# A graph network with routed feed-forward layers in one launch: fewer fetches, a turned copy of x as an input, split stores and an earlier start of the experts

## Chip, cores and metric

One core of a Trainium2 chip runs the whole program in one launch. The metric is the device time in microseconds (us), as the median of several runs.

## What is computed

Four layers over 6250 nodes of 256 features, each added to its input, all behind a layer norm:

```python
x = x + _L0_gnn_ref(_layernorm(x), src, dst, edge_weight, W, b)          # segment_sum(x[src] * weight, dst) @ W.T + b
x = x + _L0_ffn_ref(_layernorm(x)[None], ...)[0]                         # the better half of the nodes by a router: gelu FFN
x = x + _L1_gnn_ref(_layernorm(x), edge_weight1, ..., src, dst, edge_type_16)  # per-relation weight and gate, segment_sum, relu
x = x + _L1_ffn_ref(_layernorm(x)[None], ...)[0]                         # top 2 of 8 experts: gelu(x @ W1[e] + b1[e]) @ W2[e] + b2[e]
```

There are 100000 edges, sorted by destination, and 16 relations.

## The kernel before

The nodes lie reversed in 49 windows of 128 (`WINDOWS`), padded to 50 tiles (`TILES`). The program runs as a row of blocks; a block begins when every engine is through the one before it.

**Prelude** (`prelude`, block at L271). It makes the first table, norm(x) times the first graph weight, in 49 tiles of 128 rows, and the tables of numbers that order the gathers. SyncE loads x tile by tile into `acc` in five pieces (`X_CUTS`, L279). TensorE turns each tile with two transposes (L534), ScalarE copies the turned tile out of PSUM (`copy`, L319), TensorE multiplies it with the centred weight (`product`, L542, four PSUM banks, so a product waits for the row four tiles earlier), and ScalarE scales the product by the reciprocal root of the variance and writes it to `row` (`high`, L327), which SyncE stores (L286). VectorE computes the variances (L383), then the roots in three parts (`ROOTS`: tiles below 5, below 20, below 49; L390 to L407), then the step tables (L449 to L522). For the step tables it waits for small matmuls that stand at fixed places between TensorE's tiles: after tile 26 (L585, waited for at L471), after tile 28 (L589), and at tiles 32, 36, 40 and 44 (`fields`, L560).

**First gather** (`gather`, L758 and L830). POOL issues 784 indirect fetches (`EDGE_ROWS`), each of 128 rows of the table, into a ring of 32 tiles. SyncE counts what has arrived in batches of eight (`arrive`, L703) and tells POOL when ring places are free (`release`, L711). VectorE makes a weighted one-hot matrix for each step (L775, L778), TensorE multiplies (L830), ScalarE moves each finished window out (L853), and the feed-forward layer of finished windows (`Depth`) is woven in. 100000 edges fill 782 tiles (`EDGE_TILES`); the last two of the 784 hold padding alone. `late` runs the work of the last windows: each turn loads its number from a table and branches on it.

**Choose**, then **table1** (L1340 on): the second table, 16 relations wide. Each of 49 row blocks is stored with one 2 MB transfer (`store`, L1350).

**Second gather** (the same function) with the routing scores woven in, then **Place**, which sorts the nodes by expert.

**Experts** (`experts`, block at L1843). 56 places of 256 nodes each. POOL fetches the rows of a place (`fetch`, L1859 copies the indices, L1863 twice); TensorE turns them (`turn`, L1999), ScalarE copies them out (`copy`, L1962); TensorE's first matmuls (`up`, L2015 to L2017) go to ScalarE's gelu (L1971); VectorE splits the result in two fp16 halves (`split`, L1904, L1906); TensorE's second matmuls (`down`, L2030 to L2034) go to VectorE (`result`, L1930 to L1941), and POOL adds the result into the output with two indirect transfers (`add`, L1878). Two of these must not overlap, so each waits for the transfer before it (semaphore `added`). POOL runs `fetch(n + 4)` and then `add(n)` in a loop of 52 places, and four more adds. In `add`, the wait on `added` comes first, then the copy of the target numbers (L1870), then the waits for that copy and for the result:

```python
core.hold(pool, "pool", added, 16 * (SUBS * n + 1))
pool.sem_inc(y_free, 1)
pool.tensor_copy(to[b][:, :], ...).then_inc(to_done, 1)
core.hold(pool, "pool", to_done, n + 1)
core.hold(pool, "pool", y_done, SUBS * (n + 1 + AHEAD))
```

Of the kernel before, what the change touches and what calls it, by code (L numbers as in the profile page):

```python
# [26 lines left out]
F32 = mybir.dt.float32  # L27
# [6 lines left out]
P = 128  # L34
# [34 lines left out]
TILE_BATCHES = EDGE_ROWS // BATCH  # L69

# [139 lines left out]
def prelude(core, t, dram, free, spare, load):  # L210
# [24 lines left out]
    edges = spare.sb("step_edges", [P, STEP_CHUNKS * FIELDS * P], I32)  # L235
    local = w.sb("step_local", [P, STEP_CHUNKS * P], F32)
    types = spare.sb("edge_types", [P, EDGE_ROWS], I32)

    ROWS_AHEAD = 4
    xT = [spare.sb(f"t0_xT{b}", [P, D], F32) for b in range(2)]  # L240
    row = [spare.sb(f"t0_row{c}", [P, 2 * D], F32) for c in range(ROWS_AHEAD)]
    w0, w0c = w.sb("t0_w0", [P, KC * D], F32), spare.sb("t0_w0_centred", [P, KC * D], F32)
# [3 lines left out]
    x_loaded = [core.sem(f"x_loaded{k}") for k in range(len(X_CUTS) - 1)]  # L246
# [5 lines left out]
    turn_done, xT_done, mm_done, row_done, side_clear = core.sems(  # L252
        "t0_turn_done", "t0_xT_done", "t0_mm_done", "t0_row_done", "t0_side_clear")
    stored = [core.sem(f"t0_stored{c}") for c in range(ROWS_AHEAD)]
    psT = core.bank[0:2]
# [8 lines left out]
    FILL_AT = (32, 36, 40, 44)  # L264
    SLOT_AT = scan_a if (ENDS - 1).bit_length() % 2 == 0 else scan_b
# [5 lines left out]
    with nc.Block() as block:  # L271

        @block.sync
        def _(sp):
            acc = t["acc"][:, :].rearrange("p (n d) -> p n d", d=D)
# [4 lines left out]
            sp.dma_start(t["idx0"][:, :], dram["src_cols"]).then_inc(consts_loaded, 16)  # L280
            sp.dma_start(types[:, :], dram["type_cols"]).then_inc(consts_loaded, 16)
# [7 lines left out]
            for q in range(4):  # L289
                store(q)  # L290
            for name in ("b0", "wr", "b2_0"):
                sp.dma_start(t[name][:, :], dram[name].partition_broadcast(P)).then_inc(consts_loaded, 16)
# [19 lines left out]
        def _(act):  # L312
            act.dma_start(last[:, :], dram["dst_last"].partition_broadcast(WINDOWS - 1)).then_inc(dst_loaded, 16)

            def copy(n):
                act.wait_ge(turn_done, n + 1)
                if n >= 2:
                    act.wait_ge(mm_done, n - 1)
                nc.scalar.activation(xT[n % 2][:, :], psT[n % 2][:, 0:D], ACT.Copy).then_inc(xT_done, 1)  # L319
# [16 lines left out]
            def tiles(a, b):  # L336
                for n in range(a, b):
                    if n + 2 < WINDOWS:
                        copy(n + 2)
# [1834 lines left out]
```

## Time and profile before

| | |
|---|---|
| three runs | 4017.45 us median, 4015.58 to 4022.16 |
| the profiled execution | 4015.78 us, of which the span is 4013.0 |
| mean granted TensorE clock | 0.817 of full speed |
| busy of the span | TensorE 69%, POOL 47%, VectorE 43%, ScalarE 18% |

The stages in the span, by the first instructions of their blocks: prelude to 80 us, first gather to about 1545, Choose to about 1583, table1 to 2126, second gather to 3283, Place to 3338, experts to the end at 4013. A timeline row gives the start and the duration in us, the engine, the line with its operation and tiles, the number of instructions that the row joins, and in brackets how long the engine was idle before it and what ended that.

### The profile page before, as it was taken

To read this page: it belongs to the slowest core of one execution; us is meant where nothing else is said; L and a number is where in the kernel's file an instruction comes from. 1 tells how busy PE (TensorE), PEld (TensorE's weight loads), DVE (VectorE), ACT (ScalarE), POOL (GpSimd) and SP (SyncE) were. 2 spreads that over 40 slices of the span, in tenths; PEclk is the share of its full clock that TensorE was granted. 3 is DMA by queue.
4 is the path that set the end of the run, shared out by engine and by line. 5 is a ranking of instruction groups with operands and counts; after the bars stand their busy time and mean duration, and the time that the engine had idled before them with its cause. 6 is when DMAs were issued, how large, how long until landed. Compare 5 with 4: busy or idle time off the path is not lost. (4 is left out here: it accounts for less than half of the span.)

```text
span 4013.0 us, 59949 instructions
## 1 busy us (share of the span) xinstructions
PE 2776.8 (69%) x14271; PEld 2021.9 (50%) x14272; DVE 1734.3 (43%) x5663; ACT 721.9 (18%) x1906; POOL 1867.0 (47%) x1923
## 2 busy tenths in 40 slices
PE   7566666676766666999994555545454437999997
PEld 5455555555655554444442444434343325776775
DVE  6233333333332335555542444444444445554554
ACT  4011111111001001333330010000000004333332
POOL 2554554554554551000005666666666633555554
PEclk9687877877777877999996777777676767999999
DMA  6222222222222222444444444444444444222222
GB/s 205 82 77 68 81 78 68 79 77 72 79 75 72 87 73 72 202 189 194 198 195 139 134 133 136 135 131 135 133 123 133 134 164 114 47 46 46 46 47 36
DMA packets 175348, 434.58 MB, mean 108 GB/s; under 512 B 41728, under 2 KB 103808, under 8 KB 168864
## 3 DMA queue, kind: packets, MB, share of 16 engines
q0 software_dynamic: 97264, 236.73, 22.7%
q1 hardware_dynamic: 56992, 183.78, 11.9%
q10 hardware_dynamic: 21008, 13.24, 1.1%
q14 instruction: 67, 0.55, 0.0%
q8 instruction: 17, 0.28, 0.0%
HBM read 275.57 MB, written 158.04 MB: 108 GB/s over the span
## 5 line engine op out<-in xcount | busy, mean ns | idle before, releaser
L758 POOL DMA_INDIRECT g_msg<-table,idx x1568 | 1514.8, 966 | 1107.6 <-SPq L711 613.4
L830 PE MATMUL psum<-g_msg,g_hot 128*128 x3328 | 1009.3, 469 | 579.7 <-issue 377.8
L830 PEld LDWEIGHTS psum<-g_msg,g_hot 128*128 128x128 f32 x3328 | 782.5, 241 | 807.9 <-issue 669.1
L1050 PE MATMUL psum<-f_xT,w 128*128 128x128 f32 x1600 | 280.8, 314 | 303.4 <-issue 301.9
L778 DVE TENSOR_SCALAR g_hot<-iota,g_cols 128x128 f32<-128x128 f32 x1664 | 449.3, 361 | 66.9 <-issue 46.2
L1050 PEld LDWEIGHTS psum<-f_xT,w 128*128 128x128 f32 x1600 | 247.8, 223 | 329.4 <-issue 326.5
L1878 POOL DMA_INDIRECT out<-ex_y,ex_to x112 | 205.1, 1832 | 246.9 <-DMA out<-ex_y,ex_to 163.8
L1568 PE MATMUL psum<-wrel_halves,t_xhi 128*128 128x512 f16 x784 | 298.0, 380 | 1.9 <-DVE t_row L1449 1.9
L1569 PE MATMUL psum<-wrel_halves,t_xhi 128*128 128x512 f16 x784 | 298.0, 380 | 0.0
L1570 PE MATMUL psum<-wrel_halves,t_xlo 128*128 128x512 f16 x784 | 297.8, 380 | 0.0
L1016 ACT ACTIVATE f_g<-psum,b 128x128 f32<-128x128 f32 x400 | 108.5, 382 | 1008.0 <-PE psum L1050 669.4
L752 POOL MEMSET g_origin<- 128x256 f32 x1 | 0.3, 312 | 603.9 <-POOLq L1340 603.9
L1449 DVE TENSOR_SCALAR t_row<-psum,t_gate 128x256 f32<-128x256 f32 x392 | 171.3, 479 | 233.6 <-PE psum L1570 231.6
L2030 PE MATMUL psum<-w,ex_ghi 128*128 x784 | 259.9, 382 | 6.9 <-DVE ex_y L1941 6.5
L2015 PE MATMUL psum<-ex_xT,w 128*128 128x256 f16 x896 | 245.6, 274 | 10.9 <-issue 8.4
L775 DVE COPY g_cols<-step_cols 128x16 f32 x208 | 40.7, 196 | 483.8 <-remote 339.5
L1971 ACT ACTIVATE ex_g<-psum,b 128x256 f32<-128x256 f32 x448 | 172.8, 484 | 404.8 <-DVE ex_glo L1906 318.7
L2016 PE MATMUL psum<-ex_xT,w 128*128 128x256 f16 x896 | 245.2, 274 | 0.0
L2017 PE MATMUL psum<-ex_xT,w 128*128 128x256 f16 x896 | 245.2, 274 | 0.0
L981 DVE TENSOR_TENSOR side<-psum,b 128x256 f32 (+1 forms) x52 | 22.1, 424 | 514.2 <-ACT f_xT L1010 505.4
L2031 PE MATMUL psum<-w,ex_glo 128*128 x784 | 214.5, 274 | 0.0
L1529 ACT ACTIVATE t_row<-psum,t_gate 128x256 f32<-128x256 f32 x392 | 164.3, 470 | 275.4 <-PE psum L1570 275.4
(351 smaller groups left out, 3162.6 us busy)
## 6 DMA issues: line engine op xcount, KB each, us to landing
table<-t_row SPq DMA_DIRECT2D x49, 2048.0 KB, 6.3
g_msg<-table,idx POOLq DMA_INDIRECT x1568
piece_stage<-in_w SPq DMA_DIRECT2D x32, 512.0 KB
w_halves<-piece_halves SPq DMA_DIRECT2D x32, 512.0 KB
w<-w_halves SPq DMA_DIRECT2D x8, 2048.0 KB, 22.6
rows<-sc_row ACTq DMA_DIRECT2D x50, 128.0 KB
out<-acc ACTq DMA_DIRECT2D x49, 128.0 KB
table<-t_row SPq DMA_DIRECT2D x24, 256.0 KB
```

Of the source, the lines that this page charges most:

```text
L758: pool.indirect_dma_start(out=msg[:, at:at + D], out_offset=None, in_=table, in_offset=bass.IndirectOffsetOnAxis(ap=t[f"idx{g}"][:, n:n + ...
L778: last = nc.vector.tensor_scalar(hot[b][:, k * P:(k + 1) * P], t["iota32"][:, :], c3[:, k, where:where + 1], c3[:, k, weight:weight + 1], ...
L830: pe.matmul(ps, hot[b % PAIR][:, k * P:(k + 1) * P], msg[:, bass.ds(slot_at[k], D)], start=False, stop=False, skip_group_check=True).then_ ...
L1050: last = pe.matmul(out, self.w1[:, k * H + c * P:k * H + (c + 1) * P], self.xT[:, k * P:(k + 1) * P], start=k == 0, stop=k == KC - 1)
L1568: nc.tensor.matmul(out, hi, rhi, start=k == 0, stop=False)
L1569: nc.tensor.matmul(out, hi, rlo, start=False, stop=False)
L1570: last = nc.tensor.matmul(out, lo, rhi, start=False, stop=k == KC - 1)
L2015: pe.matmul(out, whi, hi, start=k == 0, stop=False)
L2016: pe.matmul(out, whi, lo, start=False, stop=False)
L2017: last = pe.matmul(out, wlo, hi, start=False, stop=k == KC - 1)
L2030: pe.matmul(psY[s][:, :], hi, both, start=c == 0, stop=False)
L2031: pe.matmul(psY[s][:, 0:D], lo, whi, start=False, stop=False)
```

## The change

- Prelude: x is an input of 128 long rows (each partition's part of all tiles in one piece), loaded by SyncE, the last piece behind the first store. A second input `xT` holds all tiles turned; ScalarE's queue loads it into `side`. The transposes and ScalarE's copies are gone. The small matmuls stand at later tiles: after tile 35, after 38, and at 43, 45, 47 and 48. A scan over 49 numbers in twelve VectorE instructions becomes one scan instruction behind a memset.
- Gathers: 782 fetches instead of 784; the last batch of six is counted in two halves; `late` loads the numbers of its first two turns ahead of both.
- Table1: the last store goes in four quarters of the columns, each as soon as it is made.
- Experts: the first four places are fetched straight by the place table, ahead of the iota and of the padding store; TensorE does half of the first `up` before it turns the second place; ScalarE runs one gelu on a column first and copies the second place in the middle of the first gelu; in `add` the copy of the targets comes before the wait on `added`; the last place goes through `down` and `result` half by half.

The core of the diff:

```diff
-            for k, (a, b) in enumerate(zip(X_CUTS, X_CUTS[1:])):
-                sp.dma_start(acc[:, a:b, :], dram["x"][a * P:b * P, :].rearrange("(n p) d -> p n d", p=P)).then_inc(x_loaded[k], 16)
+            for k in range(len(X_CUTS) - 2):
+                load_x(k)
...
-            for q in range(4):
+            store(0)
+            load_x(len(X_CUTS) - 2)
+            for q in range(1, 4):
                 store(q)
...
+            for k in range(len(X_CUTS) - 1):
+                cols = slice(X_CUTS[k] * D, min(X_CUTS[k + 1], WINDOWS) * D)
+                act.dma_start(xT[:, cols], dram["xT"][:, cols]).then_inc(xT_loaded[k], 16)
...
             def product(n):
-                pe.wait_ge(xT_done, n + 1)
+                if n in X_CUTS:
+                    pe.wait_ge(xT_loaded[X_CUTS.index(n)], 16)
...
-                    last_mm = pe.matmul(psY[n % 4], xT[n % 2][:, c * P:(c + 1) * P], w0c[:, c * D:(c + 1) * D],
+                    last_mm = pe.matmul(psY[n % 4], xT[:, n * D + c * P:n * D + (c + 1) * P], w0[:, c * D:(c + 1) * D],
...
-    FILL_AT = (32, 36, 40, 44)
+    FILL_AT = (43, 45, 47, 48)
...
-            tiles(7, 26)
+            tiles(7, 35)
             pe.wait_ge(ready, 2)
...
-            tiles(26, 28)
+            tiles(35, 38)
             pe.wait_ge(ready, 3)
...
-            for n in range(EDGE_ROWS):
+            for n in range(EDGE_TILES):
...
+            def arrive_last():
+                for b, more in zip(final, (halves[0], BATCH - halves[0])):
+                    sp.wait_ge(arrived[b], before[b] + 16 * tiles_of[b])
+                    sp.sem_inc(tiles_in, more)
...
+            def store_last(n, b, rows):
+                for k in range(PARTS):
+                    sp.wait_ge(even_done, (n + DEPTH) * EACH + (k + 1) * (EACH // PARTS))
+                    sp.wait_ge(odd_done, (n + DEPTH) * EACH + (k + 1) * (EACH // PARTS))
+                    cols = slice(k * (RELS * D // PARTS), (k + 1) * (RELS * D // PARTS))
+                    sp.dma_start(tab[rows, cols], row[b][:, cols]).then_inc(stored[b], 16)
...
             def add(n, b):
+                pool.tensor_copy(to[b][:, :], ...).then_inc(to_done, 1)
                 core.hold(pool, "pool", added, 16 * (SUBS * n + 1))
                 pool.sem_inc(y_free, 1)
-                pool.tensor_copy(to[b][:, :], ...).then_inc(to_done, 1)
                 core.hold(pool, "pool", to_done, n + 1)
...
+            fetch_first(0)
+            pool.iota(place_no[:, :], ...).then_inc(numbered, 1)
+            fetch_first(1)
+            pool.memset(none[:, :], 0.0).then_inc(none_made, 1)
...
             act.wait_ge(core.experts_in, 16 * core.experts_loads)
+            nc.scalar.activation(warm[:, :], b1[:, 0:1], ACT.Gelu)
             copy(0, 0)
-            gelu(0)
+            gelu(0, range(BANKS // 2))
             copy(1, 1)
+            gelu(0, range(BANKS // 2, BANKS))
...
-            for n in range(2):
-                turn(n, n)
-            up(0, 0)
+            turn(0, 0)
+            up(0, 0, range(BANKS // 2))
+            turn(1, 1)
+            up(0, 0, range(BANKS // 2, BANKS))
```

TensorE at the prelude's beginning, before (L534 transposes a tile of x, L542 multiplies, L575 to L580 are the first small matmuls):

```order
L568 MATMUL psum<-t_w_122,ones 128x256 x2
L542 MATMUL psum<-t_w_centred,t_xT_116 128x256 x2
L534 MATMUL psum<-ident,acc 128x128 x2
L542 MATMUL psum<-t_w_centred,t_xT_117 128x256 x2
L534 MATMUL psum<-ident,acc 128x128 x2
L542 MATMUL psum<-t_w_centred,t_xT_116 128x256 x2
```

and after (L529 multiplies; `t_w` is the weight, `side` holds the turned tiles; 14 instructions are 7 tiles):

```order
L551 MATMUL psum<-t_w_119,ones 128x256 x2
L529 MATMUL psum<-t_w_119,side 128x256 x14
L558 MATMUL psum<-ones_89,windows_passed 128x1 x7
L561 MATMUL psum<-windows_passed,ones_89 1x448 x2
L563 MATMUL psum<-ident,window_ends 1x48
L529 MATMUL psum<-t_w_119,side 128x256 x56
L568 MATMUL psum<-ones,slot_batch 49x1
L569 MATMUL psum<-ones,slot_scan_b 49x1
```

Between the weight's products no transpose is left, and 35 tiles, not 26, stand ahead of the matmuls of the slot tables.

POOL at the beginning of the experts, before (`ex_idx` are the copied indices, `ex_xin` the fetched rows):

```order
L1847 IOTA ex_place_no 128x112
L1850 MEMSET ex_none 128x256
L1852 DMA out<-ex_none 128x256
L1859 COPY ex_idx_14975<-node_at 128x2
L1863 DMA ex_xin_14971<-rows,ex_idx_14975 128x260 x2
L1859 COPY ex_idx_14976<-node_at 128x2
L1863 DMA ex_xin_14972<-rows,ex_idx_14976 128x260 x2
```

and after:

```order
L1863 DMA ex_xin_14638<-rows,node_at 128x260 x2
L1894 IOTA ex_place_no 128x112
L1863 DMA ex_xin_14639<-rows,node_at 128x260 x2
L1897 MEMSET ex_none 128x256
L1899 DMA out<-ex_none 128x256
L1863 DMA ex_xin_14640<-rows,node_at 128x260 x2
L1863 DMA ex_xin_14641<-rows,node_at 128x260 x2
```

The fetches of the first two places moved ahead of the memset and the padding store, and no copy stands before a fetch.

POOL in the loop of the experts, before (ISA and REGISTER_ALU rows are waits and counters):

```order
L1863 DMA ex_xin_14971<-rows,ex_idx_14975 128x260 x2
L156 ISA
L1870 ISA
L1870 COPY ex_to_14979<-node_to 128x2
L156 REGISTER_ALU x2
L1878 DMA out<-ex_y_15002,ex_to_14979 6400x256
```

and after:

```order
L1875 DMA ex_xin_14638<-rows,ex_idx_14642 128x260 x2
L1880 ISA
L1880 COPY ex_to_14646<-node_to 128x2
L157 ISA
L157 REGISTER_ALU x2
L1890 DMA out<-ex_y_14670,ex_to_14646 6400x256
```

The wait on the transfer before (L156, now L157) moved from the front of the copy to behind it.

## Rows read from the trace of the kernel before

**Rows 1.** Busy time by engine in one stretch, the experts (length first).

```profile
3338.00:4013.00 675.00, 627.78 (x4928) 459.15 (x4928) 327.52 (x616) 225.36 (x505) 343.40 (x339) 0.98 0.28 44
```

**Rows 2.** Timeline of TensorE in the prelude.

```profile
27.34 1.13 PE L542 MATMUL psum<-t_w_centred,t_xT 128*128 128x256 f32 x4 [3.23 <-ACT t_xT L319]
...
30.45 1.88 PE L542 MATMUL psum<-t_w_centred,t_xT 128*128 128x256 f32 x4
...
34.55 1.03 PE L542 MATMUL psum<-t_w_centred,t_xT 128*128 128x256 f32 x4
...
75.31 1.89 PE L542 MATMUL psum<-t_w_centred,t_xT 128*128 128x256 f32 x8
```

**Rows 3.** Timeline of VectorE in the prelude.

```profile
27.67 9.90 DVE L383 BATCH_NORM_STATS2 stats<-acc 128x6 f32<-128x256 f32 x30
...
41.20 0.19 DVE L407 TENSOR_TENSOR rstd<-t_poly,t_guess 128x30 f32<-128x30 f32 x1
...
49.84 0.15 DVE L471 COPY closing_col<-psum 49x1 f32<-49x1 f32 x1 [2.30 <-PE psum L586]
...
67.21 0.98 DVE L522 SCALAR_TENSOR_TENSOR idx<-idx,edge_types 128x784 int32<-128x784 int32 x1
```

**Rows 4.** GB/s moved in 40 equal slices of the first 82 us.

```profile
GB/s 31 263 316 338 347 361 348 348 350 346 352 384 292 129 169 199 191 383 306 148 168 133 156 344 341 331 357 139 135 128 128 39 108 108 128 128 132 117 203 103
```

**Rows 5.** Timeline of POOL, the first gather's first fetch.

```profile
80.69 0.94 POOL L758 DMA_INDIRECT g_msg<-table,idx  x1 [44.11 <-POOLq L271]
```

**Rows 6.** Timeline, the last fetch of each gather and VectorE's next instruction.

```profile
1521.42 0.95 POOL L758 DMA_INDIRECT g_msg<-table,idx  x1 [0.30 <-issue]
1525.62 0.18 DVE L775 COPY g_cols<-step_cols 128x16 f32 x1 [11.91 <-remote]
...
3262.13 0.94 POOL L758 DMA_INDIRECT g_msg<-table,idx  x1 [0.30 <-issue]
...
3266.41 0.17 DVE L775 COPY g_cols<-step_cols 128x16 f32 x1 [10.41 <-remote]
```

**Rows 7.** Timeline of SP and POOL, from table1's last store to the next block.

```profile
2119.53 0.34 SPq L1350 DMA_DIRECT2D table<-t_row  x1
...
2126.22 0.31 POOL L752 MEMSET g_origin<- 128x256 f32 x1 [603.86 <-POOLq L1340]
```

**Rows 8.** Timeline of POOL, TensorE and ScalarE, the start of the experts.

```profile
3338.45 0.22 POOL L1847 IOTA ex_place_no<- 128x112 f32 x1 [75.38 <-SPq L1843]
...
3341.04 1.02 POOL L1863 DMA_INDIRECT ex_xin<-rows,ex_idx  x1 [0.84 <-POOL ex_idx L1859]
...
3345.33 1.01 PE L1999 MATMUL psum<-ident,ex_xin 128*128 128x128 f16 x8 [12.88 <-DMA ex_xin<-rows,ex_idx]
...
3348.52 1.01 PE L1999 MATMUL psum<-ident,ex_xin 128*128 128x128 f16 x8 [2.18 <-DMA ex_xin<-rows,ex_idx]
...
3352.50 1.28 ACT L1971 ACT_TABLE_LOAD   x1 [5.02 <-PE psum L2017]
...
3359.08 0.28 PE L2015 MATMUL psum<-ex_xT,w 128*128 128x256 f16 x1 [1.83 <-ACT ex_xT L1962]
```

**Rows 9.** Timeline of POOL in the experts, adds and target copies.

```profile
3402.06 1.61 POOL L1878 DMA_INDIRECT out<-ex_y,ex_to  x1 [1.02 <-issue]
...
3413.13 1.62 POOL L1878 DMA_INDIRECT out<-ex_y,ex_to  x1 [1.02 <-issue]
...
3558.59 1.62 POOL L1878 DMA_INDIRECT out<-ex_y,ex_to  x1 [1.02 <-issue]
...
3569.22 0.19 POOL L1870 COPY ex_to<-node_to 128x2 int32 x1
3570.43 1.62 POOL L1878 DMA_INDIRECT out<-ex_y,ex_to  x1 [1.02 <-issue]
...
3961.10 2.22 POOL L1878 DMA_INDIRECT out<-ex_y,ex_to  x1 [1.02 <-issue]
...
4001.93 1.55 POOL L1878 DMA_INDIRECT out<-ex_y,ex_to  x1 [0.89 <-POOL ex_to L1870]
```

More of the change, by code:

```diff
@@ L207, in normed, with prelude @@
     return nc.vector.tensor_scalar(out, tile_of(src, n), col(mean, n), col(rstd, n), ALU.subtract, ALU.mult)
-def prelude(core, t, dram, free, spare, load):
+def prelude(core, t, dram, free, load):
     nc = core.nc
@@ L665, in gather @@
     origin = base or w.sb(f"{name}_origin", [P, D], F32)
-    arrived, before = core.arrived, [g * 16 * BATCH * (-(-(TILE_BATCHES - b) // BATCHES)) for b in range(BATCHES)]
+    arrived = core.arrived
+    final = [(TILE_BATCHES - 1 + k) % BATCHES for k in range(2)]
+    halves = [LAST_HALF, EDGE_TILES - (TILE_BATCHES - 1) * BATCH - LAST_HALF]
+    tiles_of = [BATCH * (-(-(TILE_BATCHES - 1 - b) // BATCHES)) + (halves[final.index(b)] if b in final else 0) for b in range(BATCHES)]
+    before = [g * 16 * n for n in tiles_of]
     tiles_in, ring_free = core.sems(f"{name}_tiles_in", f"{name}_ring_free")
@@ L686, in late @@
     def late(eng, step, tiles=False):
+        numbers = [slot_number(eng, TURNS + k) for k in range(LATE_FIRST)]
+        more = eng.value_load(t["late"][0:1, 0:1], min_val=0, max_val=GROUP_SLOTS)
         for k in range(LATE_FIRST):
-            slots(eng, step, TURNS + k, tiles)
-        more = eng.value_load(t["late"][0:1, 0:1], min_val=0, max_val=GROUP_SLOTS)
+            slots(eng, step, TURNS + k, tiles, numbers[k])
         with eng.If(more >= 1):
@@ L728, in stretch @@
                         pieces.store(sp, kind, n, p % 2)
-                        if not final or p + 2 < PER:
+                        if not ends or p + 2 < PER:
                             pieces.load(sp, kind, n + 2, p % 2)
@@ L732, in stretch @@
                             pieces.load(sp, kind + 1, p + 2 - PER, p % 2)
-            for kind in range(pieces.kinds if pieces else 0):
+            for kind in range(pieces.kinds):
                 turns = pieces.count // PER
@@ L738, in _ @@
                 stretch((kind + 1) * turns - 1, kind, True)
[L739 to L745 removed]
+            pieces.finish(sp)
             if then:
@@ L1922, in shares, with result, part @@
                 nc.vector.tensor_reduce(share[b][:, :], both(mine[b]), AX.X, ALU.add).then_inc(share_done, 1)
-            def result(n, b):
+            def result(n, b, subs):
                 e = owner(dve, n)
                 bias = b2[:, bass.ds(e * D, D)]
-                for s in range(SUBS):
+                for some in subs:
+                    part(n, b, some, bias)
+            def part(n, b, some, bias):
+                for s in some:
                     core.hold(dve, "dve", down_done, SUBS * (n + 1) + s + 1)
@@ L1938, in result @@
                 dve.wait_ge(y_free, n + 1)
-                for s in range(SUBS):
+                for s in some:
                     dve.wait_ge(whole_done, SUBS * n + s + 1)
@@ L1946, in slot @@
                     split(n + 1)
-                result(n, b)
+                result(n, b, [range(SUBS)] if left > 1 else [(s,) for s in range(SUBS)])
             dve.wait_ge(core.experts_in, 16 * core.experts_loads)
@@ L2096, in load @@
             sp.dma_start(w2[:, :].rearrange("p (c d) -> p c d", c=HC), dram["w2_0"].rearrange("(c p) d -> p c d", p=P)).then_inc(loaded, 16)
-        prelude(core, t, dram, w.at, Work(core, places["side"]), load)
+        prelude(core, t, dram, w.at, load)
         depth = Depth(core, t, w, w1, w2, loaded)
```

170 lines of the change are left out of this document (79 added, 91 removed).

## Prediction

> **What bounds the kernel now.** I read the busy time by stretch first, then the timelines at the seams of the stages, since the edits sit there. No single engine bounds the program: in the experts TensorE is busy 628 of 675 us and POOL 343 [rows 1], in the gathers the engines wait for each other, and between blocks all engines wait for the slowest. So each edit is priced at its own seam, and what one stage saves shifts everything behind it by as much. At the ends of the gathers the reader is to see that VectorE resumes 4.2 and 4.3 us after the last fetch was issued [rows 6]; after table1 that nothing runs for 6.7 us behind the last store's issue [rows 7]; at the start of the experts that TensorE waits for two fetches in turn [rows 8]; and in their loop that the distance of the places is 11.07 us at one point and 11.84 at another [rows 9].
>
> **The prelude, -4.0 us.** Before, the third root ends at 41.4 us, the slot tables' matmul lets VectorE go on at 49.84, VectorE's tables end at 68.2, TensorE's last product at 77.2 and the first fetch starts at 80.69 [rows 2, 3, 5]. After the change a tile costs TensorE half of 1.89 us, 0.95 (the last of [rows 2], where no transposes stand between two tiles); but two copies of x have to come in, 50 and 49 tiles of 131 KB, 13.0 MB. At the 350 to 384 GB/s of the early slices [rows 4] and 2 us until the flow begins, the last piece lands at 36 to 39 us; I take 37. The last 15 tiles' statistics take 15 times 0.33 (9.90 us for 30 [rows 3]), to 42.0, and the root chain from there is as long as before, from 37.6 to 41.4 [rows 3], 3.8 us: third root at 45.8, 4.4 us late. TensorE has four result banks and so stops at tile 23 until this root. From there tiles 24 to 34 stand ahead of the slot tables' matmul, 11 times 0.95, 10.4 us: 56.2. VectorE's chain behind it is 68.2 less 49.8, 18.4 us, and would end at 74.6, against 68.2 before. TensorE has 14 tiles left, 13.2 us, and about 3 us of small matmuls (an estimate: 28 of the transposes that stand in both programs): 72.5, against 77.2. The first fetch comes 3.5 us behind TensorE's end, 76.0; behind VectorE's end it needs well under that, at 76 to 77. That is 3.7 to 4.7 us earlier; I take 4.0. The one-instruction scan saves some 2 us of VectorE that I cost at nothing, because VectorE then waits for TensorE in any case; were TensorE ahead, it would count. The bounds: x in by 33 us makes it -8. If x lands 4 us later than taken, the gain is gone, and if the products behind TensorE's wait run at 1.88 instead of 1.03 us, as one did behind the wait that ended at 27.34 [rows 2], for a few tiles, it is +3. I stay with -4 because the early slices' rate is nearest.
>
> ScalarE's queue carries the turned copy while SyncE's carries x; the rate of the early slices, 350 GB/s with one queue in use [rows 4], gives no sign that a second one adds anything. The Trainium skill, "DMA: Bandwidth & Descriptors", section "Issuing engines are not separate DMA queues", says the same from the other side: all issuing engines' transfers run on the same 16 DMA engines, and a second issuer saves only its own issue time. By that rule x is later by the time of the second copy's bytes, which is rival A below; a reader who took the two queues as separate would have x at its old time, the third root at 41.4 and the gain at the bound of -8.
>
> **The gathers, -2.8 us each, -5.6.** A fetch takes 0.95 and 0.30 to the next [rows 6], 1.25 us. Two fewer end POOL's row 2.5 us earlier; VectorE resumes 4.2 us behind the last one in both gathers, so what follows comes as much earlier. The two halves of the last batch bring nothing: the final batch of steps needs all tiles. The numbers that `late` loads ahead save a load between two branches, 0.3 us, an estimate without a row of its own: between 0 and 1. Bounds for each gather: 0, if something else ends there, and -3.5.
>
> **Table1, -3.2 us.** Between the last store's issue and the next block lie 6.7 us [rows 7]. The last quarter is issued at the same moment, as it waits for the same last column. Its bytes are a quarter of 2.1 MB, three quarters fewer, 1.57 MB: at 350 to 384 GB/s [rows 4] 4.1 to 4.5 us less. Not all of the 6.7 us is transfer, and three quarters issued before may still be writing: at half of that gain, 2.1, lies the other bound. I take 3.2, nearer to the middle.
>
> **The start of the experts, -5.3 us.** The first fetch stands 2.6 us behind the block's first instruction (3338.45 to 3341.04 in [rows 8]); now it is that instruction. TensorE's first turn comes at 3342.7 instead of 3345.33. Then the old order made the first `up` wait for the second place, whose data let TensorE idle 2.18 us [rows 8]; now half of `up` runs in that time. ScalarE's table load of 1.28 us is done before. The second `up` waited 1.83 us for ScalarE's copy at 3359.08 [rows 8]; that copy now stands in the middle of the gelu. The sum of 2.6, 2.2 and 1.8 is 6.6; the 1.28 lies beside TensorE's work. Some of it overlaps: the second turn is still to be paid in the middle. I take 5.3; bounds -3.4 (2.6 and half of the rest away) and -6.6. Place's end, which sets the block's beginning, moves with the gathers.
>
> **The loop of the experts, 0.** In front of the first add of a place stands the copy of the targets, 0.19 us, directly behind the fetches and without idle time (at 3569.22 in [rows 9]): the wait on `added` was over when POOL came to it. Moving the copy ahead of that wait hides nothing here. From 3413.13 to 3961.10 lie 48 places, 11.42 us each. Bounds: all at 11.07 would be -17, all at 11.84 would be +20.
>
> **The tail, -1.0 us.** In the last four adds no fetches stand between, POOL waits for `added`, then copies, then waits 0.89 us more until the scatter at 4001.93 [rows 9]. The copy now runs under the wait: 0.9 to 1.1 us at the last place, less at the others, where the result comes last. The halves of the last place bring its first half earlier, for which POOL is not yet free: 0.
>
> **The sum:** -4.0, -5.6, -3.2, -5.3, 0 and -1.0 make -19.1 us, on the profiled execution's 4015.78: 3996.7. The median of the runs lay 1.7 us above that execution; I give 3997.0. A measurement of this kernel can tell about 0.2%, 8 us, from no change.
>
> **Rivals.** *A: the prelude pays for the second copy.* As worked out, x 4 us later than I take it and TensorE slowed behind its wait: 0 to +3 instead of -4, so 4001 to 4004. For it: 13 MB where 6.5 were, with x of 50 tiles before the third root. Against: VectorE was at its statistics without a break before (30 in 9.90 us, [rows 3]), so part of the delay falls into its slack. *B: the last two fetches were hidden,* because TensorE and VectorE have the last 16 steps to do and are the end there: 5.6 less, 4002. Against: VectorE was idle 11.9 and 10.4 us before it resumed [rows 6]. *C: the loop falls into its quick pace.* If POOL's earlier copy takes a little out of each round, all 48 places at 11.07: 17 less, 3980. Against: the copy waits for nothing now. *D: slower, by POOL in the loop.* The copy now stands ahead of the wait and of the signal that frees VectorE's result buffer, and the copy's 0.19 us and the 1.02 us from there to the scatter [rows 9] come on top of each round instead of beside the transfer of the add before: 1.21 us a place, 58 over 48 places, 4055. It decides from 19.1/48, 0.40 us a place, on: from a distance of 11.82 the whole gain is lost, and 11.84 stands already in the trace [rows 9]. Against it: TensorE, not POOL, is the bound over most of the loop [rows 1], and the order of the two is the same for a wait that is already over.
>
> The Trainium skill, "SBUF — State Buffer", section "SBUF: two separate sides", describes how POOL's descriptors wait while VectorE holds the port that the two share. By that rule a shift of POOL against VectorE's work lengthens or shortens the scatters (1.62 against 2.22 us [rows 9]); it would feed C or D alike, and no row here tells which.
>
> **Chances.** The forecast as worked out 0.56, with a range of its own of 3990 to 4002; A 0.16; B 0.11; C 0.08; D 0.09, in half of which it only eats up the gain. The range of 3985 to 4008 holds the forecast, A and B and leaves out most of C and D. Faster by over 0.2% means below 4007.7 on the profiled execution's scale: the forecast, A, B and C, less what several misses together would take: 0.80. Within 0.2%: 0.13. Slower: 0.07.
>
> **What would show it.** First fetch of the first gather at 76 to 77 us, VectorE's wait for the slot tables' matmul ending at about 56; 782 fetches in each gather; 3 to 4 us instead of 6.7 between the last store's issue and the next block; first turn 4.3 us behind the block's begin and second `up` without a wait; places 11.4 us apart. A third root behind 50 us, or a distance of 11.8 us over the loop, would make the prediction wrong.

## Result and profile after

| | before | after |
|---|---|---|
| median of 8 runs | 4017.19 us (4014.88 to 4029.82) | 4006.41 us (4000.15 to 4012.87) |
| the profiled execution, its span | 4015.78, 4013.0 | 4011.98, 4009.6 |
| mean granted TensorE clock | 0.817 | 0.820 |

The ratio is 0.9971, with a 95% interval of 0.9957 to 0.9984: 10.8 us faster, where 20 were forecast. The profiled execution of after is one of the longer ones of its kernel, 5.6 us above the median, so the seams are compared, not the two spans. All places below are worked out from starts of rows of POOL's timeline; those of before are in [rows 5 to 9], its first add starts at 3376.37.

| from, to | before | after | forecast of the difference |
|---|---|---|---|
| span's start, first fetch of the first gather | 80.69 | 84.39 | -4.0 |
| first, last fetch of the first gather | 1440.73 | 1434.92 | -2.8 |
| last store of table1 issued, next block | 6.69 | 3.01 | -3.2 |
| experts' first instruction, first add | 37.92 | 32.97 | -5.3 |
| first add, add of place 51 | 584.73 | 585.07 | 0 |
| add of place 51, end of the span | 51.9 | 53.8 | -1.0 |

**Prelude.** The list of waits of after, its first 86 us (engine, what waited, for what: us in total, times, longest):

```profile
ACT t_row L329 <- DMA table<-t_row: 14.3, 4, 6.4
DVE closing_col L466 <- PE psum L569: 14.2, 1, 14.2
DVE stats L381 <- DMA acc<-in_x: 12.8, 4, 8.3
```

The first is new: ScalarE waits for one of its four row buffers (of two tiles each), since the store that is to empty it has not landed. Its timeline shows where:

```profile
39.24 0.84 ACT L329 ACTIVATE t_row<-psum,rstd 128x256 f32<-128x256 f32 x2 [6.36 <-DMA table<-t_row]
...
46.20 1.57 ACT L329 ACTIVATE t_row<-psum,rstd 128x256 f32<-128x256 f32 x4 [2.33 <-DMA table<-t_row]
...
59.49 1.57 ACT L329 ACTIVATE t_row<-psum,rstd 128x256 f32<-128x256 f32 x4 [5.01 <-DMA table<-t_row]
```

VectorE's timeline around the third root and behind the slot tables' matmul, and POOL's first fetch:

```profile
37.74 5.00 DVE L381 BATCH_NORM_STATS2 stats<-acc 128x6 f32<-128x256 f32 x15 [1.98 <-DMA acc<-in_x]
...
46.37 0.19 DVE L405 TENSOR_TENSOR rstd<-t_poly,t_guess 128x30 f32<-128x30 f32 x1
...
64.87 0.15 DVE L466 COPY closing_col<-psum 49x1 f32<-49x1 f32 x1 [14.21 <-PE psum L569]
...
82.25 0.98 DVE L517 SCALAR_TENSOR_TENSOR idx<-idx,idx 128x784 int32<-128x784 int32 x1
...
84.39 0.95 POOL L758 DMA_INDIRECT g_msg<-table,idx  x1 [45.74 <-POOLq L270]
```

The third root ends at 46.56; the forecast was 45.8. The slot tables' matmul was forecast for 56.2 and lets VectorE go on at 64.87. From there VectorE's chain takes 18.36 us to 83.23, as it took 18.4 before, and the first fetch follows 1.2 us later. TensorE's timeline shows the way to that matmul:

```profile
39.77 17.65 PE L529 MATMUL psum<-t_w,side 128*128 128x256 f32 x72 [4.26 <-issue]
60.02 4.54 PE L529 MATMUL psum<-t_w,side 128*128 128x256 f32 x12 [2.60 <-ACT t_row L329]
64.49 0.25 PE L568 MATMUL psum<-ones,slot_batch 1*49 1x1 f32 x2
```

Counting ScalarE's 49 products from the last one back, the four at 46.20 are tiles 16 to 19. So when the third root was made, ScalarE had not reached tile 20, the first that needs it, and TensorE, four banks ahead, stood at 20 instead of 24. The windows of after and of before show what the stores ran into (length, busy time and instructions of PE, PEld, DVE, ACT and POOL, granted clock, share of the 16 DMA engines, GB/s):

```profile
30.00:45.00 15.00, 10.74 (x36) 8.59 (x36) 11.92 (x40) 3.47 (x8) 6.82 (x7) 0.79 1.03 395
...
57.40:60.00 2.60, 0.02 (x1) 0.00 (x0) 0.00 (x0) 0.51 (x2) 0.00 (x0) 1.00 1.04 366
60.02:64.40 4.38, 4.38 (x12) 3.38 (x12) 0.00 (x0) 1.99 (x5) 0.00 (x0) 0.61 0.38 131
```

```profile
30.00:45.00 15.00, 13.72 (x69) 11.24 (x68) 13.80 (x54) 8.12 (x22) 5.05 (x6) 0.93 0.69 214
45.00:62.00 17.00, 17.00 (x102) 14.44 (x101) 12.51 (x52) 11.51 (x30) 0.00 (x0) 1.00 0.70 233
```

In the second fence, of before, the DMA engines have room from 30 us on, and ScalarE waits for no store. In the first, of after, they are full to 45 us, by the two copies of x until the last piece is in at 37.7 and then by the stores, tables and edge fetches that came behind them, and full again at 57 to 60 us, while ScalarE waits its 5.01 us. What stands there in SyncE's queue are the first feed-forward layer's weights, two loads of 1 MB between the stores (before had them at 45.34 and 45.86, in emptier slices):

```profile
48.22 1.32 SPq L2123 DMA_DIRECT2D w<-in_w  x1
49.59 0.47 SPq L2124 DMA_DIRECT2D w<-in_w  x1
```

**Table1.** Timelines of SP and POOL of after, the last quarter and the next block; the four quarters land 2.6, 3.2 and 5.2 us (least, median, most) after their issue:

```profile
2116.13 0.33 SPq L1358 DMA_DIRECT2D table<-t_row  x1
...
2119.14 0.31 POOL L750 MEMSET g_origin<- 128x256 f32 x1 [598.89 <-POOLq L1341]
```

**Experts.** Timelines of POOL and TensorE of after, the start (answering [rows 8]):

```profile
3337.77 0.95 POOL L1863 DMA_INDIRECT ex_xin<-rows,node_at  x1 [72.71 <-SPq L1852]
...
3341.98 1.01 PE L2026 MATMUL psum<-ident,ex_xin 128*128 128x128 f16 x8 [9.43 <-DMA ex_xin<-rows,node_at]
...
3348.30 0.61 PE L2026 MATMUL psum<-ident,ex_xin 128*128 128x128 f16 x8
...
3353.41 0.28 PE L2042 MATMUL psum<-ex_xT,w 128*128 128x256 f16 x1 [1.09 <-ACT ex_xT L1986]
...
3370.74 1.62 POOL L1890 DMA_INDIRECT out<-ex_y,ex_to  x1 [18.40 <-DVE ex_y L1965]
```

The first turn comes 4.2 us behind the block's begin (6.9 before), the second turn without a wait (2.18 before), and the second `up` still waits 1.09 us for ScalarE (1.83 before). The end of the experts, POOL (answering the last of [rows 9]):

```profile
3993.42 1.55 POOL L1890 DMA_INDIRECT out<-ex_y,ex_to  x1 [2.94 <-DMA out<-ex_y,ex_to]
3994.41 0.77 POOL L1880 COPY ex_to<-node_to 128x2 int32<-128x2 int32 x1
3998.18 1.55 POOL L1890 DMA_INDIRECT out<-ex_y,ex_to  x1 [3.00 <-issue]
```

and the same place in before:

```profile
3996.83 1.55 POOL L1878 DMA_INDIRECT out<-ex_y,ex_to  x1 [3.10 <-DMA out<-ex_y,ex_to]
4000.84 0.19 POOL L1870 COPY ex_to<-node_to 128x2 int32<-128x2 int32 x1 [2.47 <-DMA out<-ex_y,ex_to]
4001.93 1.55 POOL L1878 DMA_INDIRECT out<-ex_y,ex_to  x1 [0.89 <-POOL ex_to L1870]
```

Before, POOL waited 2.47 us for the transfer, copied, and waited 0.89 more; after, it copies first, and the 3.00 us behind the copy hold that wait. From the start of one scatter to that of the next this is 4.76 us (3993.42 to 3998.18) instead of 5.10 (3996.83 to 4001.93), 0.3 less.

### The profile page after: what moved, and what is told of

It is laid out like the page before. It is cut to its first block and busy times, and to the rows that moved or that the text cites. A ratio compares the mean times of both kernels' runs of the same rounds, so it can differ in the third digit from the quotient of the medians.

```text
span 4009.6 us, 59632 instructions
## 1 busy us (share of the span) xinstructions
PE 2752.6 (69%) x14173; PEld 1997.7 (50%) x14174; DVE 1733.3 (43%) x5653; ACT 708.4 (18%) x1858; POOL 1865.7 (47%) x1915
## 3 DMA queue, kind: packets, MB, share of 16 engines
q1 hardware_dynamic: 51664, 183.78, 11.8%
## 5 line engine op out<-in xcount | busy, mean ns | idle before, releaser
L830 PE MATMUL psum<-g_msg,g_hot 128*128 x3328 | 992.2, 463 | 574.4 <-issue 356.2
L830 PEld LDWEIGHTS psum<-g_msg,g_hot 128*128 128x128 f32 x3328 | 770.3, 237 | 794.4 <-issue 658.9
```

Source lines behind the costliest of these rows:

```text
L830: pe.matmul(ps, hot[b % PAIR][:, k * P:(k + 1) * P], msg[:, bass.ds(slot_at[k], D)], start=False, stop=False, skip_group_check=True).then_ ...
```

## Experiments

All twelve kernels load the numbers from which waits are computed in another form than before and after: e1 to e4 by a load of their own with bounds asserted, e5 to e12 as the low 16 bits. That form costs time by itself, so e1 and e5 are the changed kernel in these forms, and the others are compared with them, by their ratios to the kernel before as it ran beside them (a median of 4060.4 us beside e1 to e4, 4018 beside the others). Each ratio is uncertain by 0.2 to 0.4%, 8 to 17 us, more than most edits; the seams of the traces tell more than the times.

| run | us | ratio to before | first fetch |
|---|---|---|---|
| e1_asserted | 4181.73 | 1.0267 (1.0225 to 1.0310) | 81.66 |
| e2_old_prelude | 4181.86 | 1.0303 (1.0277 to 1.0329) | 83.27 |
| e3_loads_apart | 4174.12 | 1.0286 (1.0256 to 1.0316) | 81.88 |
| e4_prelude_alone | 4196.92 | 1.0326 (1.0297 to 1.0354) | 81.87 |
| e5_low_halves | 4084.84 | 1.0164 (1.0141 to 1.0188) | 84.59 |
| e6_x_first | 4079.86 | 1.0165 (1.0142 to 1.0187) | 85.56 |
| e7_old_adds | 4085.90 | 1.0163 (1.0138 to 1.0188) | 82.58 |
| e8_gather_only | 4086.59 | 1.0189 (1.0164 to 1.0214) | 80.44 |
| e9_x_first_rows | 4076.32 | 1.0151 (1.0129 to 1.0174) | 84.60 |
| e10_rows_both | 4085.98 | 1.0172 (1.0149 to 1.0195) | 90.70 |
| e11_extra_fetches | 4116.44 | 1.0248 (1.0218 to 1.0278) | 82.59 |
| e12_one_store_old_order | 4086.88 | 1.0177 (1.0154 to 1.0201) | 83.79 |

**e1 and e5: the changed kernel in the two other forms.**

```diff
-                    at = t["code"][0:1, bass.ds(m * CODE, MSG_TILES + 1)]
+                    at = t["code"][0:1, bass.ds(m * CODE, BATCH)]
...
+                    at = t["code"][0:1, bass.ds(m * CODE + BATCH, MSG_TILES + 1 - BATCH)]
+                    _, ends = nc.values_load_multi_w_load_instructions(at, engines=[pe.engine], min_val=0, max_val=BANKS * BANK)
```

> The changed kernel with range assertions on the numbers that waits are worked out from (three more loads a batch on TensorE, one assertion a slot on the others); the yardstick for the runs that carry the same assertions. Both theories: between the changed kernel's 4006 us and 10 us more; prelude again with its first fetch at about 84.4 us and ScalarE waiting about 14 us for stores.

```diff
-                    at = t["code"][0:1, bass.ds(m * CODE, MSG_TILES + 1)]
+                    at = t["code"][:, :].bitcast(mybir.dt.uint16)[0:1, bass.ds(m * CODE * 2, MSG_TILES + 1, 2)]
```

> The changed kernel with the numbers that waits are worked out from loaded as the low halves of their words, no assertions; the new yardstick. Both theories: 0.997 of the kernel before, as for the change itself, if a 16-bit load costs what a 32-bit one does; 1.02 or more if it was the separate third load, not the assertions, that cost 125 us.

Neither came near the time of after: by the ratios e1 is 3.0% above it (1.0267 / 0.9971), 119 us, and e5 1.9%, 78 us. What they add is told at the end.

**e2 and e4: the old prelude in the changed kernel, and the new prelude alone in the kernel before.** e2 takes back all of the prelude's part (transposes, copies, one copy of x, the places of the small matmuls, the twelve-instruction scan); e4 takes nothing but that part.

```diff
-            for k in range(len(X_CUTS) - 1):
-                cols = slice(X_CUTS[k] * D, min(X_CUTS[k + 1], WINDOWS) * D)
-                act.dma_start(xT[:, cols], dram["xT"][:, cols]).then_inc(xT_loaded[k], 16)
+            def copy(n):
...
-    FILL_AT = (43, 45, 47, 48)
+    FILL_AT = (32, 36, 40, 44)
```

> The change without its prelude (old loads, transposes and places of the small matmuls). If the new prelude costs 3.7 us, as the two traces say: the yardstick less about 4 us, first fetch at about 80.7. If the prelude's loss belongs to that one execution: the same as the yardstick or slower.

> The kernel before with the new prelude alone. If the stages add up: first fetch at about 84.4, total about 4 us above the kernel before plus what the assertions cost. My forecast had 4 us below it.

The times don't tell: e2 differs from e1 by 0.36%, with intervals that overlap, and e4 has no counterpart in its form without the new prelude. The traces tell more. Of the new prelude as it is there are seven (after, e1, e4, e5, e7, e11, e12), with the first fetch at 81.66 to 84.59, mean 83.1; of the old one three (before, e2, e8), at 80.44 to 83.27, mean 81.5. The new prelude is 1.6 us later, uncertain by about as much: a loss is not shown, but the 4 us of the forecast did not come. No trace of it reaches the 76 us of the forecast, or 80.7. And in all eleven traces with the new order, e3, e6, e9 and e10 too, the first fetch follows VectorE's wait for the slot tables' matmul by 19.5 us (19.50 to 19.53); in the three old ones by 30.8. So what the new prelude takes is decided ahead of that matmul.

**e3: all loads of x on ScalarE's queue**, so that no store of SyncE's stands behind one in its queue. Theory: the stores are late because they stand behind x in one queue; rival: the bytes are the cause, whichever queue they are in.

```diff
-            for k in range(len(X_CUTS) - 2):
-                load_x(k)
...
             for k in range(len(X_CUTS) - 1):
+                cols = slice(X_CUTS[k] * D, X_CUTS[k + 1] * D)
+                act.dma_start(t["acc"][:, cols], dram["x"][:, cols]).then_inc(x_loaded[k], 16)
                 cols = slice(X_CUTS[k] * D, min(X_CUTS[k + 1], WINDOWS) * D)
```

> The change with all pieces of x and of its turned copy on ScalarE's queue, in turn, and the stores alone with the small loads on SyncE's. Queue theory (the first stores stand behind loads of x in SyncE's queue, so that ScalarE waits 14.3 us for row buffers and TensorE with it): these waits shrink to under 3 us, TensorE stops only for the roots, the slot tables' matmul comes at about 56 instead of 64.5, the first fetch at about 76, the total 8 us below the yardstick. Byte theory (13 MB delay the third root, and everything behind it): ScalarE's waits stay above 8 us or turn into waits for the root, first fetch at 83 or later.

The waits of e3 in the first 95 us:

```profile
ACT t_row L324 <- issue: 13.8, 3, 9.3
...
ACT t_row L324 <- DMA table<-t_row: 7.1, 3, 3.5
```

The waits named as waits for stores are half of those in after, but ScalarE stops for 13.8 us more with no releaser named. The longest of these stops is a wait for a store as well: the second store, issued at 16.2 us, took 23.0 us to land, that is until 39.2, and ScalarE went on at 39.24. The third root was early here, at 41.9, and still the slot tables' matmul let VectorE go on only at 62.36. First fetch 81.88, against 81.66 in e1: nothing gained.

**e6: x first, the turned copy's tiles 20 to 48 only when x is in.** Theory: the loads are only in the wrong order; rival as above.

```diff
+            for k in range(len(X_CUTS) - 3):
+                load_xT(k)
...
+                    if n == ROOTS[0]:
+                        act.wait_ge(x_loaded[len(X_CUTS) - 2], 16)
+                        for k in range(len(X_CUTS) - 3, len(X_CUTS) - 1):
+                            load_xT(k)
```

> The change with all of x loaded ahead of the first store again, and the turned copy of tiles 20 to 48 loaded only when x is in (issued by ScalarE between the fifth and the sixth row). Queue theory (the stores stand behind 8 MB of loads, ScalarE then waits 13 to 14 us for row buffers, TensorE with it, and the slot tables' matmul comes 8 to 10 us late): x in by 25 us, third root at 41.5 to 43, ScalarE's waits for stores under 4 us, slot tables' matmul at about 52 to 54, first fetch at 72 to 74 against 81.7 to 84.4, the total 8 us under the yardstick. Byte theory (13 MB have to pass in any order and the last rows wait for them): first fetch at 80 or later, total as the yardstick.

The waits of e6, then how long its row stores took from issue to landing:

```profile
ACT t_row L331 <- DMA table<-t_row: 11.8, 2, 8.0
```

```profile
DMA to landing us min/median/max: 2.0/3.3/17.6
```

The third root came early, its last instruction starting at 42.27, but the slot tables' matmul let VectorE go on only at 66.04, and the first fetch came at 85.56: 1 us later than e5. So the third root is not what this matmul waits for. A store that takes 2.0 us undisturbed took up to 17.6 here. The order alone is not it.

**e9 and e10: rows of 1 KB.** A third theory: a store's rows of 1 KB each wait for a load's row of 5 to 15 KB. e9 is e6 with the turned copy in rows of 1 KB; e10 is the changed kernel with both copies so.

```diff
-                act.dma_start(xT[:, cols], dram["xT"][:, cols]).then_inc(xT_loaded[k], 16)
+                rows = slice(X_CUTS[k] * P, min(X_CUTS[k + 1], WINDOWS) * P)
+                act.dma_start(xT[:, cols].rearrange("p (n d) -> p n d", d=D),
+                              dram["xT"][rows, :].rearrange("(n p) d -> p n d", p=P)).then_inc(xT_loaded[k], 16)
```

> As the run with x first, but the turned copy lies in memory tile by tile, so that it is loaded in rows of 1 KB, not of 14 to 15 KB. Alternation theory (the stores' 1 KB rows wait for a 14 to 15 KB row of the other queue each time, 0.54 to 0.68 us, so that a store lands after 16 us instead of some 5): stores land within 6 us, ScalarE's waits for them fall from 11.8 to under 4 us, slot tables' matmul at 52 to 55, first fetch at 72 to 76 against 85.6. Byte theory (the 13 MB take their time in any form): ScalarE's waits and the first fetch stay, 82 to 86.

> The change in its own order of loads, with x and its turned copy both in rows of 1 KB. Alternation theory: ScalarE's waits for stores fall from 10 to 14 us to under 6, but x's last piece comes later, since 1 KB rows moved at 350 GB/s before and not at 420: first fetch at 78 to 81. Byte theory: first fetch at 85 or later, as the rate is lower.

Stores took up to 12.8 us in e9 and 23.1 in e10 (issued at 24.2, landed at 47.3; ScalarE went on at 47.39). The waits of e9, then those of e10:

```profile
ACT t_row L333 <- DMA table<-t_row: 7.8, 2, 6.7
```

```profile
DVE stats L385 <- DMA acc<-in_x: 21.6, 4, 9.4
...
ACT t_row L333 <- issue: 16.6, 2, 12.2
```

In e9 ScalarE's waits for stores fell from the 11.8 us of e6 to 7.8, not under 4, and TensorE waited 6.0 us for the turned copy instead; its first fetch is at 84.60, 1.0 us ahead of e6 and as in e5. In e10 x itself is late (21.6 us of waits of the statistics, 12.8 in after) and the first fetch comes at 90.70. This theory falls as well: short rows for one copy gain nothing beyond the wander, and for both they make this stretch longer. Part of why shows in what was moved from 12 to 24 us (the last figure is GB/s). In this order, after has long rows and two issuers, e3 long rows and one, before rows of 1 KB and one issuer, and e10 rows of 1 KB and two:

```profile
12.00:24.00 12.00, 10.73 (x47) 8.27 (x47) 9.54 (x34) 3.33 (x6) 0.00 (x0) 1.00 1.01 428
12.00:24.00 12.00, 8.96 (x43) 6.85 (x41) 10.84 (x39) 3.43 (x6) 0.00 (x0) 1.00 1.01 425
12.00:24.00 12.00, 12.00 (x64) 9.53 (x63) 10.80 (x39) 4.51 (x12) 0.00 (x0) 1.00 1.09 353
12.00:24.00 12.00, 9.83 (x42) 7.60 (x43) 10.41 (x38) 3.32 (x6) 0.00 (x0) 1.00 1.10 348
```

**e7: the old order of the adds, and the last place in one piece.**

```diff
-                pool.tensor_copy(to[b][:, :], ...).then_inc(to_done, 1)
                 core.hold(pool, "pool", added, 16 * (SUBS * n + 1))
                 pool.sem_inc(y_free, 1)
+                pool.tensor_copy(to[b][:, :], ...).then_inc(to_done, 1)
...
-                down(n, by_chunk if left > 1 else by_half)
+                down(n, by_chunk)
```

> The change with the old adds (the copy of the targets behind the wait) and the last place in one piece. If the early copy and the halves are worth nothing: distance of the places unchanged at 11.41 to 11.47 us and the stretch from the add of place 51 to the end between 52 and 54 us, as in the changed kernel, total as the yardstick within 3 us. My forecast: that stretch 1 us longer than the yardstick's. If they cost something, which the two traces (51.9 before, 53.8 after) suggest: up to 2 us shorter.

The time is that of e5. From the first add to that of place 51: 585.1 us against 584.3 in e5, and 584.1 to 586.1 in all fourteen traces with either order. From there to the end: 54.5 in e7, 53.4 to 54.2 in the ten traces with the new order, 51.9, 53.6 and 53.9 in before, e4 and e8 with the old one. Neither the loop nor the tail shows a difference above that wander.

**e8: the gathers' part alone, in the kernel before.** Nothing else of the change is in it.

```diff
-            for n in range(EDGE_ROWS):
+            for n in range(EDGE_TILES):
...
+            def arrive_last():
...
+        numbers = [slot_number(eng, TURNS + k) for k in range(LATE_FIRST)]
```

> The kernel before with the gathers' edits alone (782 fetches, halves, numbers loaded ahead; low-half loads). My forecast: 5.6 us under the kernel before, 0.9986. If the fetches are hidden: equal. In the trace: both gathers wander by some us against the other executions, and the stretch from the last fetch of the first gather to the second gather's first is within 1 us of 605.5.

It is 0.25% above e5, 10 us, with intervals that overlap, and 1.8 us by the medians, which doesn't tell the sizes of the other parts. It serves by its seams, which are those of before: 37.7 us from the experts' first instruction to the first add, and 606.6 us from the last fetch of the first gather to the second gather's first, 605.5 in before.

**e11: sixteen more fetches at the end of each gather,** each of rows of 8 bytes into a tile that nothing reads, ahead of the last one. It makes the disputed cost eight times as large: at POOL's 1.25 us a fetch, a gather ends 20 us later, or less if the last fetches are hidden (rival B).

```diff
+                if n == EDGE_TILES - 2:
+                    for k in range(EXTRA):
+                        pool.indirect_dma_start(
+                            out=extra[:, 2 * k:2 * k + 2], out_offset=None, in_=table.rearrange("n (a b) -> (n a) b", b=2),
```

> The change with 16 more fetches of 8 bytes a row in each gather, ahead of the last real one, into a tile of their own; the last batch counts as arrived only with them. If a fetch at the end is exposed (my forecast): 16 times 1.25 us, 20 us later for each gather, total 40 us above the yardstick's 4085, 4125; VectorE idle 20 us longer at both ends. If the end is hidden by TensorE's last 16 steps (rival B): up to 10 us of each 20 disappear, total 4095 to 4105.

Timelines of POOL and TensorE of e11, the first gather's end (the second-last of its own fetches, the first of the sixteen, the last fetch, and TensorE's first work behind the gather's matmuls):

```profile
1583.55 0.95 POOL L761 DMA_INDIRECT g_msg<-table,idx  x1 [0.30 <-issue]
1584.80 0.94 POOL L766 DMA_INDIRECT g_extra<-table,idx  x1 [0.30 <-issue]
...
1604.86 0.98 POOL L761 DMA_INDIRECT g_msg<-table,idx  x1 [0.31 <-issue]
...
1622.58 3.62 PE L1048 MATMUL psum<-w,f_g 128*128 128x256 f32 x16
```

and of e5, the second-last fetch and TensorE's first work behind the gather:

```profile
1573.85 0.95 POOL L758 DMA_INDIRECT g_msg<-table,idx  x1 [0.30 <-issue]
...
1594.71 3.69 PE L1040 MATMUL psum<-w,f_g 128*128 128x256 f32 x16
```

The sixteen take their 20.06 us of POOL (1604.86 less 1584.80), though their rows have 8 bytes instead of 1 KB. The kernel became 31.6 us longer than e5, 34 by the ratios (0.84%, uncertain by 0.4), where 40 would be all of it: 1.0 us a fetch. The times alone leave 0.5 to 1.5 open, but the seams agree. From the second-last fetch to the end of the gather's matmuls pass 39.0 us in e11 and 20.9 in e5 (1583.55 to 1622.58, 1573.85 to 1594.71), 18.2 more; at the end of the second gather 30.7 and 16.4, 14.3 more: 32.5 of the 40, with some us of wander between executions. So rival B is true in part: some of the fetches' time is hidden behind matmuls that TensorE still has to do. At an average of 1.0 us, the two fewer in each gather are worth some 4 us of the 5.6 in the forecast; whether the first two of sixteen cost more or less than the average was not measured.

**e12: the last table store in one piece, and POOL's old order at the start of the experts.**

```diff
-    PARTS = 4
+    PARTS = 1
...
-            fetch_first(0)
             pool.iota(place_no[:, :], ...
-            fetch_first(1)
             pool.memset(none[:, :], 0.0).then_inc(none_made, 1)
...
-            for n in range(2, AHEAD):
+            for n in range(AHEAD):
                 fetch_first(n)
```

> The change with table1's last store in one piece and POOL's old order at the start of the experts (iota, memset, padding store, then the fetches, still without index copies). From the last store to the next block 6.5 to 6.8 us instead of about 3.1; from the experts' first instruction to the first add 35.0 to 35.5 us instead of 32.5 to 33.2. Total 6 us above the yardstick. If the fetches' place were hidden by TensorE's later waits: 32.5 to 33.2 stays.

Timeline of POOL of e12, the experts' first instruction, first fetch and first add:

```profile
3411.14 0.23 POOL L1893 IOTA ex_place_no<- 128x112 f32 x1 [77.24 <-SPq L1852]
...
3412.84 1.02 POOL L1863 DMA_INDIRECT ex_xin<-rows,node_at  x1 [0.30 <-issue]
...
3446.52 1.62 POOL L1890 DMA_INDIRECT out<-ex_y,ex_to  x1 [20.46 <-DVE ex_y L1963]
```

Behind one store 6.67 us pass to the next block (2181.28 to 2187.95), as in before, and 3.01 in after. The first add comes 35.4 us behind the block's first instruction, against 32.9 in e5 and 37.9 in before: the fetches' place is worth 2.5. The other 2.5 belong to what e12 keeps of the change: TensorE's and ScalarE's order and the missing index copies, by which its first fetch stands 1.70 us behind the block's begin instead of 2.59.

## Why the prediction missed half of its size

The time lay inside the range of 3985 to 4008, 1.6 us from its end and outside the forecast's own of 3990 to 4002; the sign was right, but the gain was 10.8 us (6 to 17 by the interval) instead of 20. By its steps:

- **The prelude, -4.0, is the step that failed.** It came out at +1.6 over all traces, +3.7 in the one pair of before and after. Rival A has its size (0 to +3), and half of its reason: TensorE was slowed behind a wait, but the third root came only 0.8 us later than taken, not 4. The sentence that was wrong is that TensorE "stops at tile 23 until this root". The prediction left out that ScalarE's rows go out through the same DMA engines as the two copies of x and the weights, and that ScalarE has only four row buffers. In e3 and e6 the root was early, at 41.9 and 42.5, and the slot tables' matmul as late as ever. Of the 8.3 us by which the slot tables' matmul missed its 56.2, the root has 0.8, the four tiles by which TensorE was behind at the root 3.8 (four times 0.95), the stop before 60.02 2.6, and the three tiles behind that stop 1.7 (4.54 less three times 0.95; the granted clock of that stretch is 0.61, mostly the lower of its two levels of 1.2 and 2.4 GHz, and was 0.91 in the 17.6 us ahead of the stop): together 8.9, with 0.6 counted twice or made up elsewhere. From that matmul on the forecast held: VectorE's chain 18.36 for 18.4. The prelude now ends by two chains at once: VectorE's is through at 83.23, and TensorE's, whose last product ends at 80.5, goes on through ScalarE's last row to a store issued at 81.1, which takes 2.0 to 2.1 us as the last ones of e6 do. Before, VectorE had 12 us to spare there.
- What is shown and what is not: the waits for row buffers stand in the trace of after and are absent in that of before, and in e3 and e10 the longest of them ends with the landing of a store that took 23 us; other queues, another order and other row lengths of the same 13 MB did not shorten the prelude (e3, e6, e9, e10). That the second copy's bytes are what keeps the DMA engines full and the stores behind them late fits all of them, and the weights' loads fit the wait at 59 us. The share of each, more row buffers, and the weights' loads at a later place were not tried.
- **One queue or two:** the forecast took the second queue to add nothing, and that held; but the rate it took was that of rows of 1 KB. From 12 to 24 us long rows moved 428 GB/s by two issuers and 425 by one, rows of 1 KB 353 by one and 348 by two (the rows at e10): here the length of the rows counts and the number of issuers doesn't. The Trainium skill, "DMA: Bandwidth & Descriptors", section "Issuing engines are not separate DMA queues", states the same, that transfers of all issuers run on the same 16 DMA engines and interleave there; the trace agrees. That also covers stores, and this is where the prediction stopped short of applying it. It is luck that x was in at 37.7 us all the same, near the 37 taken: by then 14.7 MB had passed, stores and tables among them, and not only the 13.0 of the two copies.
- **The gathers, -5.6:** the right mechanism, sized too large. e11 gives about 1.0 us a fetch instead of 1.25, -4 for the four; the 0.3 us a gather for `late` was not measured by itself. From the traces of before and after alone it can't be read: the first gather is 5.8 us shorter, but the second one 9.0 longer (1144.3 for 1135.2), though its fetches differ only at the end. The same gather differs by as much between the executions of e5 to e12 (1139 to 1152, e11 aside).
- **Table1, -3.2:** -3.7 at the seam (6.69 to 3.01). Right, slightly too small: the three early quarters delay the last one less than feared.
- **The start of the experts, -5.3:** -5.0 in the pair of traces, and -5.3 between the means (33.0 in ten traces with the new order, 38.3 in before, e4 and e8). The size is right; of its signs, the second `up` was to come without a wait and still waits 1.09 us.
- **The loop, 0:** right; e7 gives no sign of rivals C or D. 51 places take 585.07 us in after, 11.47 each, and 11.47 before.
- **The tail, -1.0:** not there. The copy did move ahead of the wait, but the forecast counted the 0.89 us behind it as hidden too, and behind the wait for the transfer most of that time remains: at the last place 0.3 us is gained, not 0.9 to 1.1. The stretch as a whole was 1.9 us longer in after, for which no cause is shown; it is 51.9 to 54.5 in all traces.

Summed: +1.6, -4, -3.7, -5.3, and 0 within 1 for loop and tail make -11.4, against -10.8 measured. That they agree so closely is partly luck, as the prelude's term alone is uncertain by some 1.6.

## What to carry to other kernels

Before a second copy of an input is loaded to save an engine's work, look at what else must pass the DMA engines in that stretch, stores and weights included, and at how many buffers the producer of those stores has: a load that lands on time can still stop the engine whose results wait behind it. Price each edit at its seam, and move a step that another engine's chain waits for with care: the slot tables' matmul went from tile 26 to tile 35, and its chain of 18.4 us, which had 12 us to spare, then ended the stage together with the last store. Where the same stage differs by several us between executions, a saving of 2.5 us is measured by making it eight times as large, as in e11.

## What was unexpected

The cost of loading numbers on the engines' sequencers. In the two groups of gather rows of the page (busy and mean ns; idle before, what ended most of it), after first, then e5:

```profile
L758 POOL DMA_INDIRECT g_msg<-table,idx x1564 | 1512.7, 967 | 1114.5 <-SPq L713 620.8
L830 PE MATMUL psum<-g_msg,g_hot 128*128 x3328 | 992.2, 463 | 574.4 <-issue 356.2
```

```profile
L758 POOL DMA_INDIRECT g_msg<-table,idx x1564 | 1511.8, 967 | 1178.7 <-SPq L713 684.4
L830 PE MATMUL psum<-g_msg,g_hot 128*128 x3328 | 1047.4, 481 | 673.3 <-issue 463.3
```

The fetches take the same time, but POOL waits 63.6 us longer for free places in the ring, and TensorE stands 107 us longer at "issue" ahead of its matmuls, which themselves take 481 ns on average instead of 463. With 16 matmuls a batch, 3328 are 208 batches: e5's 78 us are 0.37 us a batch on average, for the same numbers read as low halves of 16 bits, and e1's 119 us are 0.57, for one more load a batch and the assertions. From first to last fetch, e5's first gather is 55.6 us longer than that of after and its second 7.8; in e1 it is 111.8 and 47.9. This points to TensorE's loading of numbers as a part of the gathers' path, of the first one above all, and it was in none of the terms. That the form was the cause is an inference from these groups; no run changed the loads of TensorE alone.

The other was that a fetch's price on POOL was the same for both sizes measured: 0.94 to 0.95 us and 0.30 to the next, with rows of 8 bytes as with 1 KB.
